# A graph-transformer layer: the 38 turns of the aggregation as loops on three engines

### What does this kernel compute?

```python
def reference(x, src, dst, edge_weight, ...):      # x: 6250 x 256
    xn = _layernorm(x)
    # graph: rows gathered by edge, weighted, summed by target node
    agg = segment_sum(edge_weight[:, None] * xn[dst], src, 6250)
    x = x + (agg @ gnn_W.T + gnn_b) + _linear_attention(xn, Wq, Wkv, Wproj, bproj)
    # top 2 of 8 experts, 256 -> 1024 -> 256, relu
    return x + _moe(_layernorm(x), Wg, bg, W1, b1, W2, b2)
```

### What does the change do?

A helper takes the 38 turns in 15 stretches: nine of a single turn, which are written out, and six of 7, 4, 2, 9, 4 and 3 turns, which become loops over a counter `j`. ScalarE, VectorE and TensorE use it in the stage `graph`; GpSimd's gathers stay written out. Inside a loop the counts of the waits and the addresses that depend on the turn are functions of `j`. (`B0` is 13, `L0` 27, `L1` 32, `M2` 8, `M9` 16, `LAST` 25, `LOOPS` 38.)

```diff
--- before.py
+++ after.py
@@ -857,6 +857,17 @@
         if not (isinstance(n, int) and n <= 0):
             e.wait_ge(sem, n)
 
+    def loops(e, body):
+
+        for at, end in ((0, 1), (1, M2), (M2, B0 - 1), (B0 - 1, B0), (B0, B0 + 1), (B0 + 1, M9), (M9, LAST), (LAST, LAST + 1),
+                        (LAST + 1, L0), (L0, L0 + 4), (L0 + 4, L1), (L1, L1 + 3), (L1 + 3, L1 + 4), (L1 + 4, LOOPS - 1),
+                        (LOOPS - 1, LOOPS)):
+            if end - at == 1:
+                body(at, at)
+            else:
+                with e.Fori(at, end) as j:
+                    body(j, at)
+
     def weight(layer, n, m):
 
         if layer == 0:
@@ -1048,8 +1059,7 @@
                     weigh(j, t)
             e.wait_ge(s_ones, 4)
             fetch(0, 0)
-            for at in range(LOOPS):
-                turn(at, at)
+            loops(e, turn)
 
         def compare(e, j, t):
 
```

### What did one profiled run look like?

One profiled execution on the slowest core, in us unless ns is written; L12 is line 12 of the kernel. 1 busy time (PEld: TensorE's weight loads), 2 busy tenths in 40 slices (PEclk: granted clock), 3 DMA queues, 4 the chain that ended last, 5 costly groups with the idle time before them and its releaser, 6 DMA issues. The chain is left out here.

```text
span 2428.3 us, 48781 instructions
## 1 busy us (share of the span) xinstructions
PE 1648.6 (68%) x13448; PEld 1195.6 (49%) x13448; DVE 1426.2 (59%) x3493; ACT 1319.9 (54%) x4250; POOL 1395.8 (57%) x1333
## 2 busy tenths in 40 slices
PE   6876536666666566666664444444539999999998
PEld 3565424444444355545442111122338777777776
DVE  7997535555555565555555554555755555555554
ACT  6454335555555455555555555554646656566565
POOL 3688846666666666666666666665404444444444
PEclk8898868888888788888886556656559999999999
DMA  4022144444444443333333333542512222223222
GB/s 146 19 85 67 58 130 132 130 134 133 133 131 133 125 121 101 102 101 102 103 88 89 91 98 119 152 126 86 187 28 44 49 47 49 47 48 50 45 49 32
DMA packets 139660, 225.30 MB, mean 93 GB/s; under 512 B 33398, under 2 KB 94016, under 8 KB 139298
## 3 DMA queue, kind: packets, MB, share of 16 engines
q0 software_dynamic: 67040, 146.22, 23.7%
q1 hardware_dynamic: 66022, 69.75, 9.4%
q10 hardware_dynamic: 6364, 6.40, 0.8%
HBM read 181.40 MB, written 41.82 MB: 92 GB/s over the span
## 5 line engine op out<-in xcount | busy, mean ns | idle before, releaser
L950 POOL DMA_INDIRECT misc<-z_d,consts x902 | 860.8, 954 | 504.9 <-issue 244.8
L1196 DVE SCALAR_TENSOR_TENSOR acc<-ps,consts,acc 128x256 f32 x902 | 435.0, 482 | 559.7 <-remote 501.9
L1277 PE MATMUL ps<-misc 128*128 128x256 f16 x565 | 185.4, 328 | 305.7 <-issue 209.4
L1782 ACT ACTIVATE misc<-ps,misc 128x128 f32<-128x128 f32 x840 | 240.2, 368 | 238.8 <-PE ps L1747 166.2
L974 ACT ACTIVATE rec<-rec,misc 128x128 f16<-128x128 f16 x674 | 227.8, 391 | 197.8 <-DVE rec L1057 146.7
L1823 POOL DMA_INDIRECT out<-misc,pos x105 | 166.2, 1583 | 289.4 <-ACT misc L1847 253.6
L1747 PE MATMUL ps<-misc,big 128*128 128x128 f16 x1680 | 327.6, 220 | 0.0
L1745 PE MATMUL ps<-misc,big 128*128 128x128 f16 x1680 | 327.3, 220 | 0.2 <-issue 0.2
L1746 PE MATMUL ps<-misc,big 128*128 128x128 f16 x1680 | 327.1, 220 | 0.0
L1762 PE MATMUL ps<-big,rec 128*128 x840 | 319.7, 381 | 0.1
L974 ACT ACTIVATE misc<-rec,misc 128x128 f16<-128x128 f16 x678 | 228.5, 391 | 150.7 <-DVE rec L1057 126.0
(11 more groups left out here) (335 smaller groups left out, 3834.5 us busy)
## 6 DMA issues: line engine op xcount, KB each, us to landing
big<-in_w2T SPq DMA_DIRECT2D x60, 256.0 KB
misc<-z_d,consts POOLq DMA_INDIRECT x902
big<-xT_d SPq DMA_DIRECT2D x98, 128.0 KB
big<-in_w1T SPq DMA_DIRECT2D x32, 256.0 KB
tok_d<-misc SPq DMA_DIRECT2D x50, 132.0 KB, 2.7
xT_d<-misc SPq DMA_DIRECT2D x49, 128.0 KB
z_d<-misc SPq DMA_DIRECT2D x49, 128.0 KB
acc<-in_x SPq DMA_DIRECT2D x1, 6144.0 KB
```

The costliest lines, as they stand in the source:

```text
L950: e.indirect_dma_start(out=rows[k], out_offset=None, in_=c.z_d, in_offset=bass.IndirectOffsetOnAxis(ap=idx[u][:, k:k + 1], axis=0)).then_i ...
L1196: e.scalar_tensor_tensor(out=rows_of, in0=out_ps[t % BG], scalar=c.gain, in1=rows_of, op0=ALU.mult, op1=ALU.add).then_inc(s_add[k], 1)
L1277: e.matmul(o, w[:, 0, :], rows[k][:, 0:D], start=True, stop=False)
L1782: l = e.activation(hidden[:, m, :], h_ps[u][:, m, :], ACT.Relu, bias=b1x[u][:, m:m + 1])
```

### How fast was the old version?

| | |
|---|---|
| median of three runs | 2429.89 us (2429.68 to 2430.13) |
| the profiled execution, its own time | 2430.13 us |
| its span in the profile | 2428.3 us |
| granted TensorE clock, mean | 0.826 |
| TensorE busy | 1648.6 us (68%) |
| TensorE weight loads | 1195.6 us (49%) |
| VectorE busy | 1426.2 us (59%) |
| ScalarE busy | 1319.9 us (54%) |
| GpSimd busy | 1395.8 us (57%) |
| instructions | 48781 |

### What happened to the run time?

The edit cost 0.65% of the run time.

The changed kernel takes 2445.52 us in the median of four runs (2444.96 to 2448.07), beside 2430.01 us for the kernel before on the same chip: a ratio of 1.0065, 95% interval 1.0052 to 1.0078, so 15.5 us slower (13 to 19 us). The forecast was 2510 us, with 2400 to 2650 us as range: the direction was right, and the size was 80 us where 15.5 us were measured.

What follows compares the result with a forecast made beforehand. The prediction took the graph aggregation to be paced by a ring of GpSimd gathers, TensorE multiplications and VectorE additions. It summed 2430 + 70 (edges) + 15 (counter arithmetic) = 2515 us and predicted 2510 us, range 2400 to 2650 us.

Steps and rivals of the forecast that it cites:

- the ring: Graph aggregation: GpSimd gathers, TensorE multiplies, VectorE adds, buffers come free; 1.51 us a tile where gather and issue allow 1.25.
- An edge at 2.4 us: Looped turns of the graph stage: each iteration's edge costs 2.4 us, priced from VectorE's ranking-stage waits; 29 make 70 us.
- The edges lie on the ring: Graph stage: the edges' 70 us count in full, since TensorE, VectorE and ScalarE are only three to eight tiles apart.
- The counter arithmetic at 15 us: Some 700 looped tiles: wait counts and addresses worked out from the counter, 0 to 0.1 us a tile, taken as 15 us.
- Code traffic gives back little: Whole program: only 123 + 111 code transfers, so stalls are hardly code fetches and saved traffic gives back little.
- The rival that expected 2365 us: VectorE's 2.6 us stalls come from streaming code; loops end a third, 107 us less against 40 us of edges; faster 0.16.

### Why the prediction had the direction right and the size wrong

**The main cause.** The 15.5 us come from the counter arithmetic between the waits of the tiles, not from the loops' edges and not from how the code is brought. With the arithmetic in code that runs straight through (no branch back is ever taken), the kernel took 2439.92 us beside 2425.97 us, +0.64% (0.50 to 0.78%), as much as the +0.65% of the change. With 29 empty loops of two iterations at the same places, and no arithmetic in the turns, it took 2425.52 us, -0.03% (-0.12 to +0.06%).

**What bounds the stage: the ring held.** The forecast read the stage as a ring through GpSimd, TensorE and VectorE with ScalarE between them, at 1.51 us a tile where the gathers alone would allow 1.25 us. (19.1 us of the idle time that it divided lie ahead of the first gather; from first to last gather it is 1345.6 / 902 = 1.49 us.) The difference lies in the idle time of the gathers, 504.9 us before and 520.0 us after, with their busy time the same. So a delay on any of the engines of the ring can reach the end: with VectorE alone looped the kernel was 0.28% slower, with ScalarE alone 0.25%, with TensorE alone 0.09%, and these add up to 0.62%, as the change's 0.65% would have it.

**An edge at 2.4 us: this step failed.** The forecast took 29 x 2.4 = 70 us from two waits of VectorE in the looped ranking stage. They were not the price of an edge. The first, 2.38 us until 258.62 us, ended with ScalarE's result, as a row of the kernel before shows that the forecast did not look at:

```profile
258.12 0.47 ACT L577 ACTIVATE misc<-ps,consts 128x256 f16<-128x256 f32 x1 [2.17 <-PE ps L645]
```

ScalarE's step ends at 258.59 us, and VectorE, which waits for it, starts at 258.62 us. The branch is recorded at 258.7 us, behind the wait, and VectorE's next operation starts at 259.02 us. The second wait, until 279.23 us, ended the same way (ScalarE's step runs from 278.72 to 279.20 us) and has no branch near it at all: the nearest ones are at 258.7 and 322.6 us, and the one ahead of them, at 229.9 us, is 28.8 us earlier, not 20.6 us. In the changed kernel an edge with a taken branch adds some 0.55 us on VectorE between the last addition of a turn and the first comparison of the next (2.21 us beside 1.67 us), and with the arithmetic in straight code that gap is 1.9 to 2.1 us without any taken branch. A price near the forecast's was seen only where the code was not at hand: with two turns to an iteration, three edges of VectorE had 2.8 to 3.3 us behind the branch, each with a transfer of 8192 bytes. In the change as it was made the bodies stay at hand: none of VectorE's 29 branches has more than 0.35 us behind it, and the whole program has 175 code transfers in place of 234.

**The edges lie on the ring: this step failed too.** Even at 0.55 us, 29 edges would be 16 us. With the empty loops alone VectorE's gap was 2.16 us at an edge, 0.5 us more than before, and the kernel was not slower. The likely reason, which no run isolates: VectorE waits 2.6 us about five times in a turn already (125 times in 900 us, at 36 us a turn), and what comes once in 24 tiles is swallowed by such a wait.

**The counter arithmetic at 15 us: the right size, by luck.** The forecast had no row for this term. It took 15 us out of a span of 0 to 0.1 us a tile, which over 700 tiles is 0 to 70 us (it wrote 80 us). Measured are 15.5 us, 22 ns for each of the 696 looped tiles. The change adds 1362 register instructions on VectorE, 1107 on ScalarE and 915 on TensorE. Their mean is 56, 42 and 38 ns (46 ns for the 891 that VectorE had before), so some 166 us of sequencer time are added over three engines (2253 x 0.056 - 891 x 0.046 + 1107 x 0.042 + 915 x 0.038), and about a tenth of it reaches the end. One place where it shows is VectorE's pair of additions around the addition of a bias row: in the turns 1 to 11 they stand 1.18 us apart in place of 1.10 us, four times a turn, where a whole turn has become 0.60 us longer (36.52 us in place of 35.92 us). That the rest comes from stretches in which the ring catches up, and has no wait to hide it, is likely but not shown.

**Code traffic gives back little: right.** The rival that expected 2365 us took VectorE's stalls for waits for streamed code. They stayed (129 beside 125 between 700 and 1600 us) when the code was read once for a loop, with 47 code transfers in this stage in place of 106. The Trainium skill, Runtime: NRT & Kernel Launch, section Instruction fetch mechanics, tells of straight code as streamed ahead while the block of code at hand is executed, its cost mostly hidden. The trace agrees: 254 transfers in the kernel with straight arithmetic and 175 in the changed one, and the same +0.64% and +0.65%. The section also tells of branches as a reason to write kernels out in full; here branches whose target was at hand cost nothing that could be measured (-0.12 to +0.06% for 29 loops on three engines), and the counters were what cost.

**What stays open.** What VectorE's stalls of 2.6 us are, which both kernels have, was not tried. That the three engines' shares add up is measured, but through which waits ScalarE's 0.25% reach the end, though it has idle time ahead of most multiplications, was not followed. Nor is it known which part of the arithmetic costs: the instructions ahead of the waits, or the addresses that now come from registers. VectorE's busy time rose from 1426.2 to 1435.1 us with the change and was 1435.0 us with the arithmetic in straight code, but 1423.7 us with the empty loops. The granted TensorE clock between 327 and 1672 us was 0.78 before and with the empty loops and 0.77 in the two kernels with the arithmetic; whether this hundredth is a consequence or carries a part of the 15.5 us was not separated.

### What carries over to other kernels?

Price a loop by two terms: its edge once an iteration, and the arithmetic that turns constants in waits and addresses into values of the counter, once for every wait. On a ring of engines that already waits now and then, the first vanished at 24 tiles to an iteration and the second did not, on each engine of the ring. Before a wait in the profile is taken for the price of something, look at what ended it on the other engines at that time; "issue" beside it is no proof that nobody was waited for. And count the instructions of a body before it is made larger: with some 330 records of VectorE in an iteration the time behind the branch was ten times that with 167 (2.8 to 3.3 us beside 0.29 us), with 320 it was not yet.

### What did the runs show of the hardware?

In the changed kernel VectorE's next instruction comes 0.27 to 0.35 us after a taken branch (23 of them) and 84 ns after an untaken one (6). Where the target was no longer at hand, with two turns to an iteration, it came 2.8 to 3.3 us after. The large code transfers, 16384 bytes each, are TensorE's: with TensorE alone looped they fell from 123 to 99, and the small ones, 8192 bytes, stayed at 111. The small ones are the other engines': with VectorE alone looped they fell to 91, with ScalarE alone to 96, and the large ones stayed at 123. Reading 24 addresses into registers takes VectorE 1.6 us, once a turn, in both kernels: 38 x 1.6 = 61 us of its time, four times what the change costs.
